# Self-attention on one core: score blocks two groups ahead, three PSUM banks in each ring, fewer and longer DMAs

### Which function is being tuned?

```python
x = x + _L0_xattn_ref(_layernorm(x), ctx_512, ...)  # causal self-attention + cross-attention
x = x + _L0_ffn_ref(_layernorm(x), ...)              # 16 experts, top 4, and a shared one
x = x + _L1_xattn_ref(_layernorm(x), ctx_512, ...)
x = x + _L1_ffn_ref(_layernorm(x), ...)              # 8 experts, top 2
# in _L0_xattn_ref: T = 512, H = 16 heads of D = 16
att = jnp.einsum('bhqd,bhkd->bhqk', q, k) * scale
att = jnp.where(causal[None, None], att, -jnp.inf)
y = jnp.einsum('bhqk,bhkd->bhqd', jax.nn.softmax(att, axis=-1), v)
```

### What was edited?

`scores` now runs two whole groups ahead, in 11 blocks a group instead of 16 steps: the four heads' first 128 queries share one bank, the second 128 queries take two banks of two heads, the rest go head by head. In the shared banks a matmul of the identity with the causal constants writes the mask first, and VectorE takes one `tensor_reduce` over the bank. `keys_scores` has 11 units of at most one bank. Both rings have three banks. `turn_max` comes after the fourth unit of a group, with maxima that were made in the group before. The probabilities have four buffers, one for each block of keys, instead of two. The weights of queries and keys are reordered on VectorE at the start (and the biases by a DMA), so that the heads of a group lie beside each other: the stack is filled by 3 DMAs instead of 6 for each of queries and keys, of whole rows of 4 x 512 elements, and the maxima's rows go by one DMA instead of 4. Of the projections that come two turns ahead, one is made in each group instead of two in every second. `BEHIND` in the last stage goes from 7 to 5.

```diff
-    ROWS = ((0, 0, 1, 1, 0, 2), (0, 1, 0, 1, 2, 0))
+    SLOTS = 6
+    RUNS = (((0, 3, 0), (1, 2, 0), (2, 1, 0)), ((0, 3, 1), (0, 2, 1), (0, 1, 1)))
...
-    UNITS = 6
...
+    UNITS = ((0, 0, 1), (0, 1, 2), (0, 2, 3), (0, 3, 4), (1, 0, 1), (1, 1, 2), (1, 2, 3), (1, 3, 4), (2, 0, 2), (2, 2, 4), (3, 0, 4))
...
+    BLOCKS = ((0, 0, 4), (1, 0, 2), (1, 2, 4)) + tuple((i, h, h + 1) for i in (2, 3) for h in range(GH))
...
+    AHEAD = 2
...
-        pT = [sb("pT_even", [P, GH, T]), sb("pT_odd", [P, GH, T - P])]
+        pT = [sb(f"pT{j}", [P, GH, T - j * P]) for j in range(TPB)]
...
-        s_ps = [ps(f"s{k}", [P, T]) for k in range(2)]
-        unit = [ps(f"unit{k}", [P, 2, T]) for k in range(2)]
...
+        s_ps = [ps(f"s{k}", [P, T]) for k in range(3)]
+        unit = [ps(f"unit{k}", [P, T]) for k in range(3)]
...
-                    for u in range(4):
-                        causal(group, u)
-                    if group % KG == 1 and n + 2 < TURNS:
-                        split(n + 2, 0)
+                    what = (n + 2, KEY) if coming_k(group) else (n + 3, QUERY) if coming_q(group) else None
                     if group + 1 < GROUPS:
...
                     for a in range(2):
-                        by_head = dram(n, a).rearrange("(j h d) t -> j d h t", j=3, d=D0)
-                        for j in range(NR):
-                            sp.dma_start(stack[j * D0:(j + 1) * D0, k, a, :, :], by_head[rows[a][j], :, heads_of(group), :])\
-                                .then_inc(s_stack[k], 16)
+                        src, slot = dram(n, a), 0
+                        for part, count, step in SplitKeys.RUNS[a]:
+                            first = src.offset + (part * P + (group % KG) * GH) * T
+                            ap = [[HC * T, D0 * count]] if step else [[0, count], [HC * T, D0]]
+                            sp.dma_start(stack[slot * D0:(slot + count) * D0, k, a, :, :].rearrange("p h t -> p (h t)"),
+                                         bass.AP(tensor=src.tensor, offset=first, ap=ap + [[1, GH * T]])).then_inc(s_stack[k], 16)
+                            slot += count
...
-                    for h in range(GH):
-                        sp.dma_start(stack[KEYS:KEYS + MAX, k, QUERY, h, :], mrow[h * MAX:(h + 1) * MAX, group % 2, :])\
-                            .then_inc(s_rows[k], 16)
+                    sp.dma_start(stack[KEYS:KEYS + MAX, group % 4, QUERY, :, :], mrow[:, group % 2, :]).then_inc(s_rows[group % 4], 16)
...
+                    if group + 4 < GROUPS:
+                        fill(group + 4)
...
-                    nc.tensor.matmul(s_ps[u % 2][:, :w], stack[:KEYS, group % 4, QUERY, h, i * P:w],
-                                     stack[:KEYS, group % 4, KEY, h, :w], start=True, stop=True).then_inc(s_s, 1)
...
+                    if n >= 3:
+                        pe.wait_ge(s_mx, n - 2)
+                    bank = s_ps[n % 3][:, :w * (hi - lo)].rearrange("p (h t) -> p h t", h=hi - lo)
+                    if hi - lo > 1:
+                        nc.tensor.matmul(bank[:, :, i * P:], g.ident_bf[:, :],
+                                         g.causal_bf[:, :].unsqueeze(1).broadcast_to([P, hi - lo, P]),
+                                         start=True, stop=False, skip_group_check=True)
+                    for h in range(lo, hi):
+                        last = nc.tensor.matmul(bank[:, h - lo, :], stack[:KEYS, k, QUERY, h, i * P:w],
+                                                stack[:KEYS, k, KEY, h, :w], start=hi - lo == 1, stop=True, skip_group_check=True)
+                    last.then_inc(s_s, 1)
...
+                project(1, QUERY, (s_ve, 1))
+                project(1, KEY, (s_full[QUERY], 2))
+                for u in range(NB):
+                    scores(0, u)
+                for u in range(3):
+                    scores(1, u)
+                turn_max(0, (s_full[KEY], 2))
+                for u in range(3, NB):
+                    scores(1, u)
+                project(2, QUERY, (s_mrow, 1))
...
+                    more = group + 1 < GROUPS
+
+                    def both(u):
+                        keys_scores(group, u)
+                        scores(group + AHEAD, u)
+                    both(0)
+                    if group > 0:
+                        values(group - 1, 2)
+                    both(1)
+                    both(2)
                     if group > 0:
                         values(group - 1, 3)
-                    keys_scores(group, 2)
-                    scores(ahead + 2)
...
+                    both(3)
+                    if more:
+                        if group == 0:
+                            turn_max(1, (s_full[QUERY], 3))
+                        elif coming_v(group - 1):
                             turn_max(group + 1, (s_ve, n + 2))
                         else:
-                            turn_max(group + 1, (s_y, group))
...
+                    both(4)
+                    values(group, 0)
+                    both(5)
+                    if coming_k(group):
+                        project(n + 2, KEY, (s_mrow, group + 2))
+                    if coming_q(group):
+                        project(n + 3, QUERY, (s_mrow, group + 2))
+                    both(6)
+                    both(7)
...
+                    values(group, 1)
+                    both(8)
+                    both(9)
+                    if coming_v(group):
+                        if group > 0:
+                            project_values(n + 1, (s_y, group))
+                        else:
+                            project_values(n + 1, (s_full[KEY], 3))
+                    both(10)
...
-                    before = group * TPB + j - 1
-                    if before > 0:
...
+                    if lo == 0 and group > 0:
+                        act.wait_ge(s_pv, (group - 1) * TPB + j + 1)
+                    nc.scalar.activation(pT[j][:, lo:hi, :], unit[n % 3][:, :(hi - lo) * w].rearrange("p (h t) -> p h t", h=hi - lo),
...
-                    nc.vector.tensor_tensor_reduce(masked[:, u % 2, :w], s_ps[u % 2][:, :w], mask[:, T - w:], 1.0, NEG,
-                                                   ALU.add, ALU.max, mx[:, group % 2, i, h:h + 1]).then_inc(s_mx, 1)
...
+                    if hi - lo > 1:
+                        nc.vector.tensor_reduce(mx[:, group % 2, i, lo:hi],
+                                                s_ps[n % 3][:, :w * (hi - lo)].rearrange("p (h t) -> p h t", h=hi - lo),
+                                                AX.X, ALU.max).then_inc(s_mx, 1)
+                    else:
+                        nc.vector.tensor_tensor_reduce(masked[:, n % 3, :w], s_ps[n % 3][:, :w], mask[:, T - w:], 1.0, NEG,
...
+                for a in range(2):
+                    for m in range(CC):
+                        nc.vector.tensor_copy(wqk[:, a, m, :].rearrange("p (c d h) -> p c d h", c=CC, d=D0),
+                                              g.w0[:, a, m, :].rearrange("p (c h d) -> p c d h", c=CC, d=D0)).then_inc(s_wqk, 1)
...
-    BEHIND = 7
+    BEHIND = 5
```

More of the change, by code:

```diff
@@ L234, in stage_self_attention @@
     GROUPS = TURNS * KG
-    STEPS = GH * TPB
-    HALF = STEPS // 2
     W = 2 * D0
-    UNITS = 6
-    rows = SplitKeys.ROWS
-    NR = len(rows[0])
-    KEYS, MAX = NR * D0, 3
+    UNITS = ((0, 0, 1), (0, 1, 2), (0, 2, 3), (0, 3, 4), (1, 0, 1), (1, 1, 2), (1, 2, 3), (1, 3, 4), (2, 0, 2), (2, 2, 4), (3, 0, 4))
+    NU = len(UNITS)
+    CLEARED = (2, 4, 5, 6)
+    BLOCKS = ((0, 0, 4), (1, 0, 2), (1, 2, 4)) + tuple((i, h, h + 1) for i in (2, 3) for h in range(GH))
+    NB = len(BLOCKS)
+    AHEAD = 2
+    KEYS, MAX = SplitKeys.SLOTS * D0, 3
     QUERY, KEY = 0, 1
+    FILLS = sum(len(runs) for runs in SplitKeys.RUNS)
     with ExitStack() as st:
@@ L251, in sem @@
             return st.enter_context(nc.semaphore("sa_" + name))
+        wqk = sb("wqk", [P, 2, CC, C])
         full = sb("full", [P, 2, T])
@@ L279, in stage_self_attention, with coming_k, coming_q, coming_v @@
         s_pv, s_yo, s_yt, s_rd, s_y = sem("pv"), sem("y_out"), sem("y_back"), sem("rden"), sem("y")
[L281 to L296, removed]
+        def coming_k(group):
+            return group % KG == 0 and group // KG + 2 < TURNS
+        def coming_q(group):
+            return group % KG == 1 and group // KG + 3 < TURNS
+        def coming_v(group):
+            return group % KG == 0 and group // KG + 1 < TURNS
         with nc.Block() as block:
@@ L305, in _, with split @@
                 nc.gpsimd.tensor_copy(mask[:, T - P:], const(g, "causal")).then_inc(s_init, 1)
[L307 to L312, removed]
+                def split(n, a, step):
+                    if step == 0:
+                        pool.wait_ge(s_full[a], n + 1)
+                        nc.gpsimd.tensor_tensor(rest[:, a, :], full[:, a, :], parts[:, a, 0, :], ALU.subtract).then_inc(s_step[a], 1)
+                    if step == 1:
```

(126 more changed lines are left out.)

165 lines of the change are left out of this document (74 added, 91 removed).

### What does the profiler show before the change?

One profiled execution on the slowest core, in us unless ns is written; L12 is line 12 of the kernel. 1 busy time (PEld: TensorE's weight loads), 2 busy tenths in 40 slices (PEclk: granted clock), 3 DMA queues, 4 the chain that ended last, 5 costly groups with the idle time before them and its releaser, 6 DMA issues. The chain is left out here.

```text
span 1302.7 us, 17228 instructions
## 1 busy us (share of the span) xinstructions
PE 1008.0 (77%) x4804; PEld 615.6 (47%) x4805; DVE 594.5 (46%) x1597; ACT 429.6 (33%) x899; POOL 566.0 (43%) x703
## 2 busy tenths in 40 slices
PE   3477777878757997958999993778775299999991
PEld 1123323323224775636666661455554156666661
DVE  5334434444436774881222223888883622222220
ACT  2133343333323553744444451222221122222220
POOL 1314433144123554050444444887761436665652
PEclk9777878777768998868999997999998599999996
DMA  4432211222010000302444454332210712322333
GB/s 146 139 145 74 73 36 39 74 74 65 10 37 5 21 21 21 133 17 89 129 134 129 131 127 143 124 96 77 71 61 33 272 29 43 49 44 47 46 38 87
DMA packets 72410, 101.86 MB, mean 78 GB/s; under 512 B 14144, under 2 KB 64256, under 8 KB 71680
## 3 DMA queue, kind: packets, MB, share of 16 engines
q1 hardware_dynamic: 56336, 71.24, 16.2%
q0 software_dynamic: 15872, 29.54, 11.5%
q10 hardware_dynamic: 144, 0.38, 0.1%
HBM read 70.44 MB, written 32.57 MB: 79 GB/s over the span
## 5 line engine op out<-in xcount | busy, mean ns | idle before, releaser
L621 DVE CUSTOM_DVE_ANT_0 sa_masked<-sa_ps_s,sa_mask 128x128 bf16<-128x128 f32 (+3 forms) x256 | 119.4, 489 | 187.5 <-PE sa_ps_s L428 184.8
L1939 DVE COPY el_hT<-el_h 128x128 f32<-128x128 f32 (+1 forms) x136 | 55.7, 409 | 311.6 <-PE el_h L1889 311.6
L1764 POOL DMA_INDIRECT el_xg<-rows_l,FROM x120 | 115.1, 959 | 126.5 <-PE el_x L1871 112.8
L1858 PE MATMUL el_gu<-gate_up_sb_l,el_xT 128*128 x320 | 146.4, 601 | 1.8 <-ACT el_xT L1911 1.8
L1905 ACT ACTIVATE el_sil<-el_gu 128x128 f32<-128x128 f32 (+1 forms) x136 | 50.5, 371 | 229.3 <-PE el_gu L1858 229.3
L1858 PE MATMUL el_gu<-shared_weights,el_xT 128*128 x384 | 110.9, 413 | 11.1 <-issue 7.4
L428 PE MATMUL sa_ps_s<-sa_stack 96*128 96x128 bf16 (+3 forms) x256 | 90.2, 383 | 20.2 <-DVE sa_mx L621 14.4
L449 PE MATMUL sa_ps_unit<-sa_stack 99*128 99x512 bf16 (+3 forms) x256 | 75.9, 411 | 33.9 <-DMA sa_stack<-sa_mrow 33.9
L573 ACT ACTIVATE sa_pT_even<-sa_ps_unit 128x1024 f32<-128x1024 f32 x48 | 49.0, 1023 | 128.7 <-PE sa_ps_unit L449 127.3
L1858 PEld LDWEIGHTS el_gu<-shared_weights,el_xT 128*128 128x128 f32 x384 | 66.6, 193 | 49.1 <-issue 43.8
L1858 PEld LDWEIGHTS el_gu<-gate_up_sb_l,el_xT 128*128 128x128 f32 x320 | 58.5, 193 | 61.3 <-issue 61.3
(11 more groups left out here) (235 smaller groups left out, 1918.3 us busy)
## 6 DMA issues: line engine op xcount, KB each, us to landing
sa_stack<-split_keys SPq DMA_DIRECT2D x192, 64.0 KB, 2.3
sorted_y_l<-el_yg SPq DMA_DIRECT2D x96, 128.0 KB, 2.6
split_keys<-sa_parts SPq DMA_DIRECT2D x16, 384.0 KB, 2.7
shared_weights<-gate_up_l SPq DMA_DIRECT2D x1, 4352.0 KB, 13.9
rows_l<-x_xn SPq DMA_DIRECT2D x32, 128.0 KB, 1.7
shared_weights<-down_l SPq DMA_DIRECT2D x8, 512.0 KB, 3.9
down_sb_l<-down_l SPq DMA_DIRECT2D x1, 2176.0 KB, 8.9
X<-x SPq DMA_DIRECT2D x1, 2048.0 KB, 9.6
```

The source lines that it names most:

```text
L621: nc.vector.tensor_tensor_reduce(masked[:, u % 2, :w], s_ps[u % 2][:, :w], mask[:, T - w:], 1.0, NEG, ALU.add, ALU.max, mx[:, group % 2, i ...
L1764: nc.gpsimd.indirect_dma_start(xg[:, t % R, :], None, g.rows[m.name], bass.IndirectOffsetOnAxis(ap=g.FROM[:, t - first:t - first + 1], axi ...
L1858: last = nc.tensor.matmul(gu_ps[r % 2][:, n:n + w], xT[:, r % 2, c, :], gate_up[:, e_mid, c, n:n + w], start=c == 0, stop=c == CC - 1)
L1939: nc.vector.tensor_copy(hT[:, r % 2, :, :].rearrange("p c n -> p (c n)"), h_ps[:, :I]).then_inc(s_he, 1)
```

### How fast was the old version?

| | before |
|---|---|
| median of 3 runs | 1306.2 us |
| the profiled execution's own time | 1304.56 us |
| its span in the profile | 1302.7 us |
| mean granted TensorE clock | 0.871 of full speed |
| TensorE matmul busy | 1008.0 us (77%) |
| VectorE busy | 594.5 us (46%) |
| GpSimd busy | 566.0 us (43%) |
| ScalarE busy | 429.6 us (33%) |
| first and last matmul of self-attention start near | 26.4 and 374.6 us |

### What was predicted before the run?

TensorE, with about 4.3 us of idle in each group, was taken to bound self-attention. 1306 less 80 us there and 8 us in the last stage gave 1218 us, range 1196 to 1250.

### What happened to the run time?

New time over old: 0.9445, so faster.

| | before | after |
|---|---|---|
| median | 1305.88 us (4 runs) | 1233.37 us (4 runs, 1231.59 to 1236.01) |
| ratio to before, 95% interval | | 0.9445 [0.9431, 0.9459] |
| profiled execution's own time, its span | 1304.56, 1302.7 us | 1235.14, 1233.4 us |
| first unit of keys' scores starts | 70.11 us | 84.76 us |
| self-attention ends (next stage's first matmul) | 376.35 us | 313.58 us |

The change makes the kernel 72.5 us faster. In the profiled executions the span falls by 69.3 us, and it adds up by stage: 14.7 us lost before the first unit, 77.4 won from there to the end of self-attention, 2.9 lost between there and the last stage's first gather, 9.0 won in the last stage and 0.5 behind it.

The account below looks back on a forecast made before the run.

Parts of the forecast that it names:

- The main cause: Self-attention, end of each group: most of about 4.3 us idle was the maxima's chain, which leaves the path a group early.
- Five microseconds a group: Steady self-attention: a group goes from 19.0 to 14 us, 5 less, over 16 groups 80 us.
- The clock: Self-attention, after the idle: some busy time is paid at 1.2 GHz; at full clock 14.7 us becomes near 11.3.
- The forecast's other case: Self-attention: if the clock stays at 0.77, a group takes about 16 us and the gain is nearer 56 us.
- ScalarE and VectorE can carry it: Self-attention: more, shorter exponentials were claimed to be work that ScalarE, at 6.3 to 7.5 us, can carry.
- The last stage, 8 us less: Last stage: two fewer tiles of lag remove most of the queue of adds before the final one, about 8 us less.
- the start: Before self-attention's steady part: gains little, fewer DMAs against half a group more of scores and the reordering; no size given.
- The strongest way to a slower time: Self-attention: single-bank units, ScalarE and VectorE chain on each other, 20 us a group, 1315 us; chance of slower 0.02.

### Why was the prediction right in its mechanism and short by 15 us?

The kernel was forecast at 1218 us (1196 to 1250) and took 1233.4 us, 0.9445 of before, where 0.933 had been forecast.

**The main cause** is the place of the maxima's chain. Before, a group's maxima were finished late in the group ahead of it, and their split, turn, evacuation and DMA had to land before its first unit could start: of the 4.6 us that TensorE was idle in a group, 2.7 were waits for this chain (16.8 us for the row and 12.4 for the split in 11 groups), and 0.4 are left (4.6 us for the row). With scores two groups ahead the maxima are turned after the fourth of eleven units. With only that turn moved to the group's end, and all banks, buffers and DMAs of the change kept, the kernel took 1306.6 us, 73 us more, and the whole gain was gone. The rival, that third banks, single-bank units and more buffers made the gain, was tried with two banks in each ring and two buffers: 1240.4 us, only 7 us more. Two things limit this. The turn at the group's end stands further back than it did before the change (3.8 us of wait for the row in a group, not 1.5), so the 73 us are the worth of its place in the new kernel and not a share of the gain. And the score blocks merged in shared banks and the projections spread over the groups, with their splits on GpSimd, were not tried alone; what they bring is open.

**Five microseconds a group**: said, 19.0 us to 14; found, 20.2 to 14.9, so 5.3 won. The 19.0 was misread. The three stretches it rested on are 18.9 to 19.1 us long, but the middle one is shorter than its group, which lasts 21.7 us from first unit to first unit (166.50 to 188.17): the pair of groups from one first unit at 147.55 us to the next but one at 188.17 takes 40.6 us. The difference was still right, as the group after was set too low by almost as much: 2.2 us of waits were allowed and 2.5 found, and busy time was put at 11.8 us and is 12.4, since the clock rose to 0.93 of full speed and not all the way; in the two groups from 127.42 to 157.12 us, at a granted clock of 1.00, it was 11.8, as forecast. From the first unit to the end of the stage 77.4 us were won, against 80 forecast.

**The clock**: said, that part of the busy time was paid at 1.2 GHz because of the gap, and would not be without it. It holds: busy time fell from 15.6 to 12.4 us a group, with as many matmuls, and the granted clock rose from 0.76 to 0.93; with the late turn it is 0.87 and 13.7 us, although TensorE is then idle 6.8 us in a group. So a gap at the group's end costs 1.3 us of busy time in the new kernel; the other 1.9 of the 3.2 us are won even with this gap, where the waits for the split and for the score blocks' banks are gone, and which part of the change won them was not tried. The Trainium skill (TensorE: Matmul & The Clock Gate, Part 1: The HAM clock gate) says that the array runs at 1.2 or at 2.4 GHz, by how busy it has been; the trace agrees, with 0.63 us and 0.39 us for the same 512 columns. The forecast's other case, the clock staying at 0.77, was added up wrong: busy time of 14.7 us, the mask and 2.2 us of waits make over 17 us a group, not 16, and a gain nearer 30 us than 56. It did not come.

**ScalarE and VectorE can carry it**: this holds. They are busy 7.6 and 7.9 us of a 14.9 us group. What is left of TensorE's idle time waits for the cleared probabilities on GpSimd (13.2 us in 11 groups) and for the projections' evacuation (10.0 us).

**The last stage, 8 us less**: found, 9.0 us in the traces, and 8.1 us when only the lag was put back to seven (1241.5 us). The additions still land one after another, 4.4 us apart, but only one or two wait at the end.

**The step that failed is the start**: it was said to gain little, with fewer DMAs weighed against half a group more of score blocks and the reordering, and no term was given for it. It lost 14.7 us (first unit at 84.76 instead of 70.11 us), which is most of what the forecast is short by (15.4 us by the median; 18.7 by the stages of the traces, where self-attention also gained 2.6 us less than said and 2.9 were lost behind it).

6.6 of the 14.7 us are lost before the first fill is issued, at 46.11 instead of 39.47 us. This is the reordering of the weights ahead of the first projection: that one starts at 29.55 instead of 26.45 us, and after the wait it and the second run at the low clock, 3.8 us each instead of 2.0 (half a microsecond of the 6.6 is there when the stage begins). With all fills in DMAs of 16 rows the first fill went out at 45.77 us and the kernel took 1215.9 us; without the reordering as well, at 39.81 us and 1210.9 us. How much of it is paid varies: in the run with only the repeated reads split, the second projection ran at the high clock and the first fill went out at 43.28 us. The longer pieces that the reordering buys bring nothing measurable by themselves (29.6 us from the first fill to the first unit, 29.9 with short ones); what they allow is fewer issues.

The other 8.0 us are lost between the first fill and the first unit, which took 38.7 us instead of 30.6. The DMAs were counted and not looked at. Of the queries' three fill DMAs, one reads the same 16 rows three times and one twice, by an outermost step of zero with a count of 3 or 2. With only those split into DMAs of 16 rows this stretch took 24.4 us and the kernel 1207.6 us, 26 us less, though the keys' DMAs over 48 rows stayed. Of the 26 us, 14.2 are in this stretch, 2.8 ahead of the first fill, which the repeats don't touch, and 8.9 in the groups. In the 8 us from 58 to 66 us the DMA engines had a busy share of 0.15 at 57 GB/s with the repeats, and 0.70 at 173 GB/s without. A share of 0.15 is 2.4 engines of 16. Behind these DMAs the second turn's store took 13.1 us to land (2.5 is the median), and the second turn's fills, the row of maxima and the first unit stood in line behind it; the row, issued at 74.05 us, let the first unit start only at 84.76. The Trainium skill states the rule (DMA: Bandwidth & Descriptors, why a DMA increments its semaphore by 16 and not by 1): a DMA from this queue runs on the largest number of engines, up to 16, that divides the outermost size of both patterns. By that rule the two DMAs run on 3 and 2 engines, and the keys', with 48 and 32 rows outermost, on 16; the shares and the landing time (3.2 us for 192 KB of different rows) agree.

**The strongest way to a slower time**, single-bank units chaining with ScalarE and VectorE up to 20 us a group, did not come: even with two banks in each ring a group takes 15.2 us.

Open is what makes the 2.9 us more between self-attention and the last stage; no run was made for it, and it is less than the 4 us by which executions of one kernel differ in total.

### What carries over to other kernels?

When a small result must travel through four engines and a DMA before the next block of work can start, make it one whole block earlier: extra banks and buffers could not stand in for that here (7 us against 73). After a change that merges DMAs, read the busy share of the DMA engines beside the bytes moved: a low share while others wait for a landing (here 0.15 at 57 GB/s) can mean that a DMA sits on a few engines, and a repeat as the outermost dimension of its source is the first thing to look for. Give work that a change puts ahead of a stage a term of its own in the forecast, the clock behind the wait included (here 6.6 us). Measure a period between two like events an even number of groups apart before taking a per-group number from it.

### What did the runs show of the hardware that was not expected?

- A DMA of 192 KB over 48 different rows in pieces of 4 KB lands in 3.2 us. With repeated reads among the fills the DMA engines go on for 8 us at a share of 0.15 and 57 GB/s, and a store of 384 KB issued behind them takes 13.1 us instead of 2.5.
- 1 KB pieces with the repeats kept made it worse, not better: 1284.6 us against 1233.4, with 48 issues of 0.54 us each for a turn and a share of 0.22 in the same stretch.
- With the turn at the group's end, a gap of 3.8 us on average in a group of 20.5 costs more than itself: against the kernel after, busy time rises by 1.3 us a group (13.7 against 12.4) with the same matmuls.
- The second projection, the same four matmuls about 5 us behind the same wait for the reordered weights, took 3.75 us in one execution and 1.96 us in another; with it the first fill moved by nearly as much.
